# Class attention: even and odd heads in two row halves of a stack of their own

**Trace summary.** One profiled execution on the slowest core, in us unless ns is written; L12 is line 12 of the kernel. 1 busy time (PEld: TensorE's weight loads), 2 busy tenths in 40 slices (PEclk: granted clock), 3 DMA queues, 4 the chain that ended last, 5 costly groups with the idle time before them and its releaser, 6 DMA issues.

```text
span 519.7 us, 13601 instructions
## 1 busy us (share of the span) xinstructions
PE 432.4 (83%) x4912; PEld 295.8 (57%) x4926; DVE 376.5 (72%) x963; ACT 289.7 (56%) x659; POOL 172.6 (33%) x335
## 2 busy tenths in 40 slices
PE   5368989998998988988888887545699989999996
PEld 3245656666665656756666664321466756666653
DVE  3367888777787797898988885646667767878742
ACT  2105756766565656665566565520265756676673
POOL 8702364223332454655554554410101010101000
PEclk9999999999999999999999999855679999999999
DMA  3574335443353244554355412402131321323100
GB/s 106 163 168 119 83 80 125 106 117 65 95 126 95 62 98 96 121 128 125 96 123 132 119 36 64 109 13 64 38 67 38 76 48 38 78 47 78 38 18 20
DMA packets 56198, 44.39 MB, mean 85 GB/s; under 512 B 9938, under 2 KB 53316, under 8 KB 53828
## 3 DMA queue, kind: packets, MB, share of 16 engines
q1 hardware_dynamic: 56132, 43.52, 35.5%
HBM read 22.70 MB, written 20.54 MB: 83 GB/s over the span
## 4 chain that ended last, share of the span: by engine, by line
PE 43%; DMA 17%; issue 13%; DVE 10%; POOL 8%; ACT 6%; SPq 3%; ACTq 0%; POOLq 0%
PE ps_v L611 10%; DMA stk<-part_scr 8%; PE ps_b L546 8%; PE ps_a L565 8%; DMA stk<-cls_t 6%; POOL pr L1115 6%; DVE nm L904 3%; DMA max_scr<-mt 2%; ACT pr L846 2%; PE bench L666 2%; PE bench L667 2%; PE bench L699 1%; PE bench L638 1%; PE bench L689 1%; PE ps_a L579 1%
## 5 line engine op out<-in xcount | busy, mean ns | idle before, releaser
L904 DVE TENSOR_REDUCE nm<-ps_a 128x2 f32<-128x512 f32 (+2 forms) x368 | 222.5, 638 | 53.2 <-PE ps_a L565 52.2
L846 ACT ACTIVATE pr<-ps_b 128x384 f32<-128x384 f32 (+1 forms) x384 | 196.2, 528 | 79.3 <-PE ps_b L546 76.5
L565 PE MATMUL ps_a<-stk 96*128 96x256 bf16 (+2 forms) x768 | 135.3, 268 | 14.6 <-DMA stk<-cls_t 9.9
L546 PE MATMUL ps_b<-stk 99*128 99x256 bf16 (+2 forms) x768 | 134.8, 259 | 4.8 <-ACT pr L846 4.4
L611 PE MATMUL ps_v<-pr,vv 128*32 128x256 f32 (+2 forms) x1536 | 89.7, 351 | 8.6 <-POOL pr L1115 7.9
L565 PEld LDWEIGHTS ps_a<-stk 96*128 96x128 bf16 x768 | 73.9, 102 | 35.7 <-DMA stk<-cls_t 13.2
L1115 POOL TENSOR_SCALAR_AFFINE_SELECT pr<-pr 128x256 f32<-128x256 f32 (+1 forms) x128 | 65.0, 539 | 49.8 <-ACT pr L846 49.7
L546 PEld LDWEIGHTS ps_b<-stk 99*128 99x128 bf16 x768 | 64.1, 99 | 26.6 <-ACT pr L846 11.5
L611 PEld LDWEIGHTS ps_v<-pr,vv 128*32 128x32 f32 x1536 | 41.5, 110 | 37.7 <-POOL pr L1115 11.5
L1109 POOL TENSOR_SCALAR_AFFINE_SELECT pr<-pr 128x1024 f32<-128x1024 f32 x32 | 35.2, 1099 | 80.7 <-ACT pr L846 80.7
L579 PE MATMUL ps_a<-mask_w,identb 128*128 128x384 bf16 x128 | 41.9, 327 | 5.9 <-DMA stk<-part_scr 4.6
(11 more groups left out here) (144 smaller groups left out, 527.7 us busy)
## 6 DMA issues: line engine op xcount, KB each, us to landing
stk<-part_scr SPq DMA_DIRECT2D x48, 384.0 KB
part_scr<-parts SPq DMA_DIRECT2D x48, 192.0 KB, 3.1
part_scr<-parts SPq DMA_DIRECT2D x48, 128.0 KB, 2.5
part_scr<-parts SPq DMA_DIRECT2D x48, 64.0 KB, 2.1
stk<-max_scr SPq DMA_DIRECT2D x96, 6.0 KB
out_dram<-xr SPq DMA_DIRECT2D x8, 128.0 KB, 3.1
xr<-in_x_dram SPq DMA_DIRECT2D x1, 896.0 KB, 5.5
max_scr<-mt SPq DMA_DIRECT2D x32, 12.0 KB
```

The source lines that it names most:

```text
L546: last = pe.matmul(ps_b[:, i % 2, at:at + b - a], stk[0:KB, buf, h, 1, t * P:(t + 1) * P], stk[0:KB, buf, h, 0, a:b], start=True, stop=True)
L565: return pe.matmul(dst, stk[0:KA, buf, h, 0, t * P:(t + 1) * P], stk[0:KA, buf, h, 1, a:b], start=start, stop=True, skip_group_check=True)
L846: act.activation(pr[:, i % RING, 0:wd], ps_b[:, i % 2, 0:wd], ACT.Exp, scale=SCALE).then_inc(exp_done, 1)
L904: dve.tensor_reduce(dst, src, AX.X, ALU.max, negate=True).then_inc(max_taken, 1)
```

**Starting point.**

| what | value |
| --- | --- |
| time, median of 3 runs | 524.4 us (521.81 to 529.21) |
| the profiled execution's own time | 521.41 us |
| its span | 519.7 us |
| TensorE matmul busy (PE) | 432.4 us (83%) |
| VectorE busy (DVE) | 376.5 us (72%) |
| ScalarE busy (ACT) | 289.7 us (56%) |
| GpSimd busy (POOL) | 172.6 us (33%) |
| mean granted TensorE clock | 0.957 |
| chain that ended last, largest lines | PE L611 10%, DMA stk<-part_scr 8%, PE L546 8%, PE L565 8%, DMA stk<-cls_t 6% |

**Reference program.**

```python
q, k, v = (x @ W_qkv).reshape(Bx, Nx, 3, H, D) ...
sim = (qg_n * q_n).sum(-1).mean(-1)               # cosine with a fixed query, tokens after the first REG=5
sim = (sim - sim.min()) / (sim.max() - sim.min()) # over the whole batch
pos = sim > 0.9
def masked_attn(tok_mask):                        # the 5 register tokens are always keys
    l = jnp.where(key_mask, logits, -inf); a = softmax(l); return a @ v
x_pos, x_neg = masked_attn(pos), masked_attn(~pos)
reg_out = (x_pos[:, :REG] + x_neg[:, :REG]) * 0.5
tok_out = jnp.where(pos, x_pos[:, REG:], x_neg[:, REG:])
x = x + concat([reg_out, tok_out]) @ W_proj + b_proj
```

**Modification.** The class layer gets a stack `stc` of its own in which even heads lie in partitions 0 to 63 and odd heads in 64 to 127: 48 rows of terms, 2 of class, 3 of maxima. A matmul of a head takes 50 (first pass) or 53 rows (second pass) of one row half. In a slot the second pass of head `c` and the first pass of the half after next on a head of the other parity are issued in turn (`both_passes`). The register queries of two heads are laid block-diagonally, so one matmul takes both. Stack, class rows and maxima are each loaded by two transfers, one per row half; four halves instead of two are loaded ahead of the stage. Copying the register queries moves from GpSimd to VectorE (`reg_queries`), and GpSimd fills the key side of the new stack with ones in slot 7.

```diff
-            return [("full", i) for i in range(HH)] + [("reg", 0)]
+            return [("full", i ^ 1) for i in range(HH)] + [("reg", 0)]
...
+        stc = sb("stc", [P, 2, HP, 2, S], BF16)
...
+                if kind(u) == CLASS:
+                    if kind((g - 4) // 2) == CLASS:
+                        sp.wait_ge(scores, HH * (half_no[g - 4] + 1))
+                        sp.wait_ge(filled, turn("reg_scores", g - 4) + 1)
+                    sp.wait_ge(stc_ones, 1)
+                    src = part_scr[u].rearrange("t (d h a) s q -> a (t d) h s q", d=HD, a=2)
+                    for a in range(2):
+                        sp.dma_start(stc[64 * a:64 * a + CLS, buf, h0 // 2:h0 // 2 + PH],
+                                     src[a, :, h0 // 2:h0 // 2 + PH]).then_inc(stack_sem(g), 16)
+                    return
...
-                for s in range(2):
-                    at = 2 * (B * s + bb)
-                    c = cls_t[at:at + 2, :].unsqueeze(1).broadcast_to([2, HH, S])
-                    sp.dma_start(stk[CLS:CLS + 2, buf, h0:h0 + HH, s, :], c).then_inc(stack_sem(g), 16)
+                for a in range(2):
+                    r = 64 * a + CROW
+                    c = cls_t[2 * bb:2 * bb + 2, :].unsqueeze(1).broadcast_to([2, PH, 2 * S])
+                    sp.dma_start(stc[r:r + 2, buf, p0:p0 + PH].rearrange("k h s q -> k h (s q)"),
+                                 c).then_inc(stack_sem(g), 16)
...
+                if kind(u) == CLASS:
+                    p0 = h0 // 2
+                    v = m[:, 0:NT * HH].rearrange("k (a h t) q -> a k h (t q)", t=NT, a=2)
+                    for a in range(2):
+                        r = 64 * a + XROW
+                        sp.dma_start(stc[r:r + 3, buf, p0:p0 + PH, 0, :], v[a]).then_inc(max_ready[g % 2], 16)
+                    c = m[:, NT * HH].rearrange("k (h r) -> k h r", h=PH)
+                    for a in range(2):
+                        r = 64 * a + XROW
+                        sp.dma_start(qxs[r:r + 3, buf, p0:p0 + PH, 16 * a:16 * a + 16],
+                                     c[:, :, 16 * a:16 * a + 16]).then_inc(max_ready[g % 2], 16)
+                    return
...
+                if n == CLASS0 - 2 and h == 0:
+                    for gg in range(2 * CLASS0, 2 * CLASS0 + 4):
+                        stacks(gg)
                 if n == CLASS0 - 2 and h == 1:
-                    stacks(2 * CLASS0)
-                    stacks(2 * CLASS0 + 1)
-                    class_rows(2 * CLASS0)
-                    class_rows(2 * CLASS0 + 1)
-                elif kind((g + 3) // 2) == CLASS and g + 3 > 2 * CLASS0 + 1:
+                    for gg in range(2 * CLASS0, 2 * CLASS0 + 4):
+                        class_rows(gg)
+                elif kind((g + 3) // 2) == CLASS and g + 3 > 2 * CLASS0 + 3:
                     stacks(g + 3)
                     class_rows(g + 3)
...
+            def class_scores(g, c, t):
+                buf, r, i, h = (g // 2) % 2, 64 * (c % 2), HH * half_no[g] + c, PH * (g % 2) + c // 2
+                return pe.matmul(ps_b[:, i % 2, S * t:S * (t + 1)], stc[r:r + KX, buf, h, 1, t * P:(t + 1) * P],
+                                 stc[r:r + KX, buf, h, 0, :], start=True, stop=True)
...
+            def class_first(g, i, c, t):
+                buf, r, no, h = (g // 2) % 2, 64 * (c % 2), chunk_base[g] + i, PH * (g % 2) + c // 2
+                return pe.matmul(ps_a[:, no % 3, S * t:S * (t + 1)], stc[r:r + KC, buf, h, 0, t * P:(t + 1) * P],
+                                 stc[r:r + KC, buf, h, 1, :], start=True, stop=True, skip_group_check=True)
...
+            def both_passes(g, c, i, c2):
+                if c == 0:
+                    pe.wait_ge(max_ready[g % 2], max_count(g))
+                    pe.wait_ge(stack_sem(g + 2), stack_count(g + 2))
+                pe.wait_ge(exp_done, HH * half_no[g] + c - 1)
+                pe.wait_ge(max_taken, chunk_base[g + 2] + i - 2)
+                class_scores(g, c, 0)
+                class_first(g + 2, i, c2, 0)
+                class_scores(g, c, 1).then_inc(scores, 1)
+                class_first(g + 2, i, c2, 1).then_inc(max_scores, 1)
...
+            def reg_queries(g):
+                buf, p0 = (g // 2) % 2, PH * (g % 2)
+                dve.wait_ge(stack_sem(g), stack_count(g))
...
+                for dst in (qxf, qxs):
+                    for a in range(2):
+                        last = dve.tensor_copy(dst[64 * a:64 * a + CLS, buf, p0:p0 + PH, 16 * a:16 * a + REG],
+                                               stc[64 * a:64 * a + CLS, buf, p0:p0 + PH, 0, 0:REG])
+                last.then_inc(qx_ready, 1)
...
+                if g == 7:
+                    pool.memset(stc[:, :, :, 1, :], 1.0).then_inc(stc_ones, 1)
```

More of the change, by code:

```diff
@@ L42, in layer_kernel @@
     KB = MROW + 3
-    NM = NT * HH + 2
+    NM = NT * HH + 1
+    HP = NH // 2
+    PH = HH // 2
+    CROW, XROW, KC, KX = CLS, CLS + 2, CLS + 2, CLS + 5
     RING = 12
@@ L253, in layer_kernel @@
         stk = sb("stk", [P, 2, NH, 2, S], BF16)
-        qx = sb("qx", [P, 2, NH, 32], BF16)
-        qx_cls = sb("qx_cls", [1, 2, 2, NH, 32], BF16)
+        stc = sb("stc", [P, 2, HP, 2, S], BF16)
+        qxf = sb("qxf", [P, 2, HP, 32], BF16)
+        qxs = sb("qxs", [P, 2, HP, 32], BF16)
+        qx_cls = sb("qx_cls", [1, 2, 2, HP, 32], BF16)
         pr = sb("pr", [P, RING, 2 * S])
@@ L275, in layer_kernel @@
         mt = sb("mt", [3 * NM, 2, P], BF16)
-        px = sb("px", [P, HH, NT, XC])
+        px = sb("px", [P, PH, NT, 2, XC])
         otx = sb("otx", [P, 2, XC])
@@ L295, in layer_kernel @@
         pos = sb("pos", [P, B, NT])
-        cls = sb("cls", [P, NT, 2, B, 2], BF16)
-        cls_t = sb("cls_t", [4 * B, S], BF16)
+        cls = sb("cls", [P, 2, NT, B, 2], BF16)
+        cls_t = sb("cls_t", [2 * B, 2 * S], BF16)
         ps_a = ctx.enter_context(nc.psum_tensor("ps_a", [P, 3, 512], F32))
@@ L334, in layer_kernel @@
         ends_ready, span_ready, cls_ready = map(sem, ["ends_ready", "span_ready", "cls_ready"])
-        class_consts = sem("class_consts")
+        class_consts, stc_ones = sem("class_consts"), sem("stc_ones")
         stored = sem("stored")
@@ L385, in stack_count @@
                 if live(gg // 2):
-                    total += 16 * (1 + (2 if kind(gg // 2) == CLASS else 0))
+                    total += 16 * (4 if kind(gg // 2) == CLASS else 1)
             return total
@@ L392, in max_count @@
                 if live(gg // 2):
-                    total += 16 * (NT + 1 if kind(gg // 2) == CLASS else NT)
+                    total += 16 * (4 if kind(gg // 2) == CLASS else NT)
             return total
@@ L435, in stacks @@
                     sp.wait_ge(stacks_zero, g // 2 + 1)
-                if g - 4 >= 0 and kind((g - 4) // 2) == CLASS:
-                    sp.wait_ge(filled, turn("reg_scores", g - 4) + 1)
                 sp.dma_start(stk[0:CLS, buf, h0:h0 + HH],
@@ L443, in class_rows @@
             def class_rows(g):
-                u, h0, buf = g // 2, HH * (g % 2), (g // 2) % 2
+                u, p0, buf = g // 2, PH * (g % 2), (g // 2) % 2
                 wait_cleared(sp, "turn_class", 0)
                 bb = UNITS[u][1]
-                for s in range(2):
-                    at = 2 * (B * s + bb)
-                    c = cls_t[at:at + 2, :].unsqueeze(1).broadcast_to([2, HH, S])
-                    sp.dma_start(stk[CLS:CLS + 2, buf, h0:h0 + HH, s, :], c).then_inc(stack_sem(g), 16)
+                for a in range(2):
[3 more added lines that the diff above has]
+                                 c).then_inc(stack_sem(g), 16)
             def max_rows(g):
@@ L461, in max_rows @@
                                  m[:, HH * t:HH * (t + 1)]).then_inc(max_ready[g % 2], 16)
-                if kind(u) == CLASS:
-                    c = m[:, NT * HH:].rearrange("k a c -> k (a c)").rearrange("k (h r) -> k h r", h=HH)
-                    sp.dma_start(qx[MROW:MROW + 3, buf, h0:h0 + HH, :], c).then_inc(max_ready[g % 2], 16)
             def store_parts(u):
@@ L499, in _ @@
                 if g == 3:
-                    sp.wait_ge(qx_made, 2)
-                    for k in range(2):
-                        sp.dma_start(qx[CLS + k:CLS + k + 1], qx_cls[0:1, k]).then_inc(small_in, 16)
+                    sp.wait_ge(qx_made, 4)
+                    for a in range(2):
+                        r = 64 * a + CROW
+                        sp.dma_start(qxf[r:r + 1], qx_cls[0:1, a]).then_inc(small_in, 16)
+                        sp.dma_start(qxs[r:r + 1], qx_cls[0:1, a]).then_inc(small_in, 16)
                 if live((g + 1) // 2):
@@ L544, in second_pass @@
                 at = 0
+                if kind(u) == CLASS:
+                    for t in range(NT):
+                        last = class_scores(g, c, t)
+                    last.then_inc(scores, 1)
+                    return
                 for t, a, b in SPANS[kind(u)]:
@@ L585, in first_pass @@
                     for t in range(NT):
```

(70 more changed lines are left out.)

**Outcome.** The edit cost 2.2% of the run time.

The changed kernel takes 534.23 us (median of 4 runs) beside 525.21 us before: ratio 1.0217, 95% interval 1.0178 to 1.0255. By the ratio it is slower by 2.2%, and the time is outside the forecast range. Medians are over all executions of a kernel, while the ratios, always to the kernel before run beside it, leave out disturbed executions and so are not quotients of the medians.

A forecast was written before the change was run, and what follows sets the result against it. The prediction took class slots to stay bound by SyncE's loop (maxima stored and loaded, then stack and class rows issued), nearly level with TensorE. Sum: 524.4 - 6 + 1 - 0.5 = about 519 us; likeliest 518.5, range 507 to 529.

The forecast's parts named there:

- The loop stays: Class stage: SyncE still moves maxima before issuing stack and class rows; a loop-bound slot changes -0.2 to +0.4 us, twelve about +1 us.
- Without the loop a slot could fall to about 7 us: Class stage: without SyncE's chain of maxima store, loads, then stack and class rows, a slot could take about 7 us.
- the 1.8 us of TensorE time: Class slot: overlapping row halves make a head's two passes cost 0.22 us per matmul pair once, removing 8 x 0.22 us.
- Loading four halves ahead saves 6 us at the start: Start of the class stage: first slots no longer wait for loads, some 3 us shorter each, 6 us in all.
- Filling with ones costs 0 to 2 us: Before the class stage: GpSimd's filling of the new stack with ones may cost 0 to 2 us.
- The -0.5 us: Last term of the forecast's sum, 524.4 - 6 + 1 - 0.5, given without a stated place or reason.
- The way to the other side: Class stage: added issues and two half-size stack transfers lengthen the loop by 1 us in twelve slots, giving about 530 us.
- the forecast's favourable case: Class stage: the new layout lets class rows land a microsecond sooner; twelve slots bring 12 us more, about 507 us.

**Why the prediction was wrong, and where it was right.**

The forecast was about 519 us, 6 us faster; measured were 534.23 us against 525.21, ratio 1.0217.

**The main cause.** In nearly every second class slot TensorE's first matmul waits for a chain on SyncE's queue: store the maxima, wait for the store, load them, and only then issue the stack and class rows that this matmul reads. The change made TensorE's part shorter but left this chain, and it made both passes of the slot's first head wait for it, where the second pass had gone ahead before. So the saving became idle time: 1.0 to 1.6 us at the start of three of the last eight slots. The clock fell to 1.2 GHz in stretches (granted clock 0.50 from 478 to 482 us) that the kernel before didn't have in these slots. The last eight class slots took 9.35 us on average, against 8.72. With the stack and class rows issued right behind the store, nothing else changed, they took 8.14 us and the kernel 526.2 us (ratio 1.0039 instead of 1.0217).

**The second cause** is the filling of the new stack with ones on GpSimd in the self-attention stage. It took 3.51 us, and in that time a cast of VectorE that splits the maxima took 3.46 us instead of 0.17; TensorE waited 2.54 us for the result, and the slot took 10.30 us instead of 7.70. With the fill moved to the end of the cross-attention the slot took 7.72 us and the ratio was 1.0139, with both repairs 0.9995.

**What stays open.** The chain held up the kernel before as well: with its class loads issued early it took 518.95 us, ratio 0.9894. So the chain explains that the gain stayed away and only part of why the kernel became slower: with both repairs the change is level with the kernel before, but 1.0% slower than that kernel with the same early loads, and no run isolates this rest. The traces of the two kernels with early loads (spans 526.5 and 518.8 us; the fill not moved) say where to look, though each is a single execution. From the first to the last class store the change is ahead, 125.16 us against 127.34. It is behind by 5.4 us at the last store of the cross-attention (2.6 us of it the fill), by another 2.6 us from there to the first class store (49.72 against 47.16), and by 1.9 us after the last one.

**"The loop stays, so a slot changes by -0.2 to +0.4 us, about +1 us over twelve slots": right at the full clock, wrong in the sum.** The full-clock slots among those eight are mostly 8.7 to 9.3 us, against 8.3 to 9.1 before. From the third class store to the last, though, thirteen slots took 123.31 us instead of 115.04, 8.3 us more. The step that failed is that this term took TensorE's clock as given: it foresaw that the slot stays bound by the loop, and not what comes with the idle time. Two of the eight slots took 11.14 and 11.13 us; the window from 480 to 510 us has a granted clock of 0.83, and one of 420 to 430 us has 0.60, each after slots in which TensorE waited. The kernel before had 1.00 in all windows from 400 to 510 us. The Trainium skill, "TensorE: Matmul & The Clock Gate", Part 1, says that the clock has two levels and follows how busy the engine has been; the traces agree with two levels, 0.50 from 478 to 482 us and 1.00 from 470 to 476 us. What decides the fall stays open: ten extra matmuls at the start of each slot held the clock at 1.00 from 440 to 510 us, but with a head's matmuls put in one row half, so that they take longer, the clock was no better (0.910 to 0.913 against 0.911 to 0.927).

**"Without the loop a slot could fall to about 7 us": wrong.** With the chain out of the way it fell to 8.14 us; the old kernel with the same reordering has 8.39 us. VectorE alone was then busy for 35.48 of 40 us, 7.2 us of such a slot. And the 1.8 us of TensorE time had been counted at 0.22 us per head, as if nothing else changed. The changed kernel's timeline of TensorE shows what a head costs (start us, us):

```profile
447.81 0.28 PE L584 MATMUL ps_b<-stc 53*128 53x256 bf16 x1
...
448.14 0.38 PE L778 MATMUL bench<-ident,otx 128*8 128x128 f32 x2
448.45 0.28 PE L584 MATMUL ps_b<-stc 53*128 53x256 bf16 x1
...
455.44 0.28 PE L584 MATMUL ps_b<-stc 53*128 53x256 bf16 x1
...
455.68 0.27 PE L584 MATMUL ps_b<-stc 53*128 53x256 bf16 x1
```

The same in the kernel before, where the scores of the second pass start at 439.80:

```profile
439.80 0.39 PE L546 MATMUL ps_b<-stk 99*128 99x256 bf16 x2
440.02 0.38 PE L565 MATMUL ps_a<-stk 96*128 96x256 bf16 x2
440.25 0.38 PE L722 MATMUL bench<-ident,otx 128*8 128x128 f32 x2
440.47 0.38 PE L546 MATMUL ps_b<-stk 99*128 99x256 bf16 x2
```

Before, head and transposes took 0.45 + 0.22 = 0.67 us. After, 0.33 + 0.31 = 0.64 us: the four matmuls do overlap, two heads in a row starting 0.24 us apart (455.44 and 455.68), but each step between row halves and full height takes about 0.1 us more (0.33 instead of 0.24 us, 0.31 instead of 0.22), and most heads stand between such steps. The Trainium skill, "TensorEngine Tiling (Array Packing)", section Tiling Modes, states that a change of the tiling mode drains the engine; the trace agrees, with this 0.1 us. The overlap isn't worthless: without it, in the same layout, a head took 0.55 us instead of 0.33 to the operation behind it, just the 0.22 us that were counted, and the ratio was 1.0475. The steps took that gain back.

**"Loading four halves ahead saves 6 us at the start, as the first two slots no longer wait for loads": wrong.** In the kernel before, TensorE was busy for 18.78 of the 18.84 us from 372.52 to 391.36, with a granted clock of 0.50 up to 382 us: these slots were long by the clock and not by a wait. In the changed kernel 15.04 us passed from the first to the third class store instead of 18.66, 3.6 us gained. But the first class store came 49.75 us after the last one of the cross-attention instead of 47.24, and the slot behind the third gave back 1.9 us (10.80 against 8.90; TensorE idle 2.02 us, granted clock 0.89). From the last store of the cross-attention to the fourth class store it was 75.59 us against 74.80: nothing was gained.

**"Filling with ones costs 0 to 2 us": slightly under,** and the sum had no term for it. It was 2.6 us in its slot. The -0.5 us that the sum does have stands in the prediction without a reason, and no run shows it.

**The way to the other side that the forecast named, a loop longer by 1 us in twelve slots,** is not how it came. The added issues did cost 0.89 us from the store to the end of the class rows' issue (4.88 us against 3.99). But the first matmul that reads these rows came 1.97 us after that, against 3.03: class rows that land a microsecond sooner, the forecast's favourable case, came true as far as this shows, and the issues used it up. The full-clock slots are nearly as long as before, and the loss lies in half-clock slots, in the fill and in the part left open.

**What to carry to other kernels.**

Ahead of making the busiest engine faster, look for a second chain of nearly the same length; here it was a queue that issued in program order, and moving the loads ahead of a wait on that queue gave 1.1% in the old kernel with no change to the arithmetic. When a repair makes a new layout look even, give the old layout the same repair before judging: here it was then 1.0% ahead. Time saved on TensorE that turns into waiting can be lost again, as the clock may fall. Place a large fill on GpSimd where VectorE has nothing urgent to do. Overlapping row halves pays where such matmuls stand together; between full-height ones, count the switches.

**What the runs showed of the hardware that was not expected.**

- A step between matmuls in row halves and full-height ones cost about 0.1 us each way: two heads in a row start 0.24 us apart, but 0.31 to 0.33 us pass from a head's start to that of a full-height operation, and two transposes between heads took 0.31 us instead of 0.22.
- More TensorE work did not bring the clock back where it was half-height work in one row half: 0.910 to 0.913.
- While GpSimd's fill ran, a VectorE cast of 128 x 16 from f32 to bf16 took 3.45 or 3.46 us in each of four traces; without the fill beside it the same cast took 0.17 or 0.18 us.
- A GpSimd memset of 128 x 4096 bf16 took 3.51 us.
